# Cross attention of a seven-stage transformer: scores once, exponentials transposed, output normalised in rows and transposed back

**Profiler page.** How to read it: one execution, slowest core, us unless ns; L and a number is a source line. 1 busy time by engine, 2 the same in 40 slices (tenths; PEclk the granted TensorE clock), 3 DMA queues, 4 the chain that set the end, 5 groups by cost and what they waited for, 6 DMA issues and landing times.

```text
span 3382.4 us, 74104 instructions
## 1 busy us (share of the span) xinstructions
PE 2249.1 (66%) x25288; PEld 1811.8 (54%) x25289; DVE 1746.1 (52%) x4405; ACT 1092.1 (32%) x2141; POOL 961.6 (28%) x1140
## 2 busy tenths in 40 slices
PE   4988688888844864999999649532221456666660
PEld 3666487788832552777777536321111235655660
DVE  3565577777763336788888544444445222111125
ACT  2333276777731322222222113121111113323330
POOL 1111310000134352000000033234555515555551
PEclk9899698998957985999999759655555678777775
DMA  1000000000031121000000311200112222222215
GB/s 72 1 0 1 24 15 14 14 14 14 17 105 46 50 66 33 2 0 0 0 0 0 111 48 31 104 20 31 38 39 72 60 65 76 71 71 71 76 52 224
DMA packets 123058, 147.91 MB, mean 44 GB/s; under 512 B 27199, under 2 KB 103547, under 8 KB 121147
## 3 DMA queue, kind: packets, MB, share of 16 engines
q1 hardware_dynamic: 97779, 98.63, 10.0%
q0 software_dynamic: 25088, 46.59, 4.2%
HBM read 90.24 MB, written 59.36 MB: 44 GB/s over the span
## 4 chain that ended last, share of the span: by engine, by line
PE 40%; DVE 23%; issue 17%; another core or an unknown queue 8%; ACT 5%; SPq 2%; POOL 2%; DVEq 2%; DMA 1%; ACTq 0%; POOLq 0%
PE psum L2153 4%; DVE scratch L1274 3%; PE psum L2173 3%; PE psum L819 3%; PE psum L837 3%; PE psum L1374 2%; PE psum L2147 2%; PE psum L1368 2%; PE psum L1395 2%; ACT scratch L926 2%; PE psum L427 1%; DVE scratch L2492 1%; SPq L1950 1%; PE psum L2127 1%
## 5 line engine op out<-in xcount | busy, mean ns | idle before, releaser
L2469 DVE COPY scratch<-psum 88x512 f32<-88x512 f32 (+2 forms) x156 | 107.4, 688 | 568.6 <-remote 287.4
L2000 POOL DMA_INDIRECT m_sorted_x<-scratch x352 | 341.9, 971 | 127.9 <-issue 112.0
L926 ACT ACTIVATE scratch<-psum 128x1024 bf16<-128x1024 f32 x320 | 322.8, 1051 | 25.0 <-PE psum L819 24.1
L2023 POOL DMA_INDIRECT m_y<-xnT,scratch x224 | 220.2, 983 | 354.5 <-ACT xnT L2265 291.3
L2153 PE MATMUL psum<-scratch,xnT 128*128 x784 | 220.9, 436 | 125.9 <-issue 77.9
L819 PE MATMUL psum<-scratch 128*128 128x128 bf16 x2560 | 212.7, 230 | 64.9 <-ACT scratch L926 48.5
L2023 POOL DMA_INDIRECT m_y<-scratch x200 | 196.6, 983 | 176.9 <-ACT scratch L2265 121.7
L837 PE MATMUL psum<-scratch 128*128 128x32 bf16 x7680 | 245.7, 178 | 0.1
L2153 PEld LDWEIGHTS psum<-scratch,xnT 128*128 128x128 f32 x784 | 160.6, 244 | 155.9 <-issue 146.8
L837 PEld LDWEIGHTS psum<-scratch 128*128 128x128 bf16 x7680 | 231.4, 97 | 0.2 <-ACT scratch L926 0.2
L2173 PE MATMUL psum<-scratch 88*128 (+2 forms) x1248 | 190.0, 301 | 60.4 <-ACT scratch L2265 32.1
(11 more groups left out here) (350 smaller groups left out, 5236.4 us busy)
## 6 DMA issues: line engine op xcount, KB each, us to landing
scratch<-m_sorted_x SPq DMA_DIRECT2D x432, 65.0 KB, 1.8
scratch<-m_y SPq DMA_DIRECT2D x16, 1024.0 KB, 6.0
scratch<-in_m_up SPq DMA_DIRECT2D x1, 5808.0 KB
m_sorted_x<-scratch POOLq DMA_INDIRECT x352
m_sorted_x<-in_m_pad SPq DMA_DIRECT2D x83, 65.0 KB
scratch<-scratch SPq DMA_DIRECT2D x32, 168.0 KB, 2.5
scratch<-in_ctx SPq DMA_DIRECT2D x2, 2048.0 KB, 11.1
scratch<-m_y SPq DMA_DIRECT2D x16, 256.0 KB, 2.8
```

The lines of the kernel that those rows point to most:

```text
L926: nc.scalar.activation(oh[n % 4], places_at[n % 2], ACT.Relu).then_inc(rla.sem, 1)
L2000: nc.gpsimd.indirect_dma_start(out=sorted_x, out_offset=bass.IndirectOffsetOnAxis(ap=index[i][:, n:n + 1], axis=0), in_=staged[i][:, n * R ...
L2023: nc.gpsimd.indirect_dma_start(out=y_rows, out_offset=bass.IndirectOffsetOnAxis(ap=y_index[q][:, i:i + 1], axis=0), in_=ys[q % RING][:, i ...
L2469: nc.vector.tensor_copy(hTs[u % 2][0:rows], bank[6 + u % 2][0:rows, :]).then_inc(hc.sem, 1)
```

**Starting point.**

| what | before |
|---|---|
| time, median of 3 (lowest to highest) | 3078.65 us (3078.62 to 3094.9) |
| the profiled execution's own span | 3382.4 us |
| busy in it: PE, PEld, DVE, ACT, POOL | 2249.1, 1811.8, 1746.1, 1092.1, 961.6 us |
| chain that ended last, by engine | PE 40%, DVE 23%, issue 17%, ACT 5% |
| first and last reciprocal of the stage (L1274) | 1374.3 and 1907.3 us |

**Task.**

```python
xn = layernorm(ctx_1024, ln1_w, ln1_b);  ln = layernorm(_layernorm(x), ln2_w, ln2_b)
q = ln @ Wq;  k, v = split(xn @ Wkv)                    # b, 128, 16, 64
q = q * (1.0 + scale[:, None, :, None]) + shift[:, None, :, None]
qk = einsum('bihd,bjhd->bhij', q, k) * 64 ** -0.5
attn = softmax(qk)
x = x + einsum('bhij,bjhd->bihd', attn, v).reshape(b, 128, 1024) @ Wout
```

**Change tried.** Scores are computed once, by `natural`. ScalarE takes the exponential straight from banks 0 and 6, one instruction a head, with the negative maximum as bias and the row's sum as a second output; the factor 64 ** -0.5 is put into the gain and shift of the queries. TensorE transposes the exponentials, raw, to banks 2 and 3 (`turn`), and VectorE copies them to SBUF. `weigh` now has the exponentials as weights and the values as the moving operand, and gives rows of queries in bank 4. VectorE multiplies them by the inverted sums, 8 a half, TensorE transposes the product back into bank 4 (`turn_out`) and ScalarE copies it to where the out-projection reads it. Q and K are projected a step earlier, Q into bank 1 and K into bank 5; V alternates between both. GpSimd's copies of the context move with them. The diff, cut to its core (declarations, renamed counters and the first steps are left out):

```diff
@@ pool
-                p.wait_ge(pj.sem, pj.at(g, 6 * (b - GB + 1)))
-                nc.gpsimd.tensor_copy(cT[:, b * P:(b + 1) * P], cnT[:, ds((g * GB + b) * P, P)]).then_inc(ct.sem, 1)
+        def turn_in(g, b):
+            p.wait_ge(vp.sem, vp.at(g, 2 * (b - GB + 1)))
+            nc.gpsimd.tensor_copy(cT[:, b % GB * P:(b % GB + 1) * P], cnT[:, ds((g * GB + b) * P, P)]).then_inc(ct.sem, 1)
@@ dve
         def row_max(g, b, half):
...
+            v.wait_ge(nat.sem, nat.at(g, 2 * b + half + 1))
             for part in range(2):
+                ins = nc.vector.tensor_reduce(nm[:, heads(b, half, part)], nat_bank[part].rearrange("p (t k) -> p t k", t=4),
+                                              X, ALU.max, negate=True)
+            ins.then_inc(mx.sem, 1)
-        def split_max(g, b, c):
...
-        def normalise(g, b, half, c):
-            v.wait_ge(av.sem, av.at(g, 4 * b + 2 * half + 2))
-            c.link(nc.vector.reciprocal(rsum, bank[5]))
-            v.wait_ge(yd.sem, yd.at(g, b))
-            nc.vector.tensor_tensor(aoT[:, half * GT:(half + 1) * GT], bank[4], rsum, ALU.mult).then_inc(aon.sem, 1)
+        def invert(g, b, half):
+            v.wait_ge(ex.sem, ex.at(g, 2 * b + half + 1))
+            at = b % 2 * H + half * 8
+            nc.vector.reciprocal(share[:, at:at + 8], total[:, at:at + 8]).then_inc(inv.sem, 1)
+        def normalise(g, b, half):
+            v.wait_ge(av.sem, av.at(g, 2 * b + half + 1))
+            v.wait_ge(inv.sem, inv.at(g, 2 * b + half + 1))
+            v.wait_ge(aot.sem, aot.at(g, 2 * b + half))
+            at = b % 2 * H + half * 8
+            by_pair = lambda a: a.rearrange("p (i s e) -> p s i e", s=2, e=DH)
+            nc.vector.tensor_tensor(by_pair(ao), by_pair(bank[4]),
+                                    share[:, at:at + 8].rearrange("p (s i) -> p s i", s=2).unsqueeze(3)
+                                    .to_broadcast([P, 2, 4, DH]), ALU.mult).then_inc(norm.sem, 1)
+        def copy_turned(g, b, half):
+            for part in range(2):
+                v.wait_ge(tp.sem, tp.at(g, 4 * b + 2 * half + part + 1))
+                v.wait_ge(av.sem, av.at(g, 2 * (b - 1) + half + 1))
+                nc.vector.tensor_copy(pT[half][part], turned_bank[part]).then_inc(pc.sem, 1)
-        def step(g, b, c):
...
+        def step(g, b):
             if more(g, b + 1):
                 row_max(g, b + 1, 0)
+            invert(g, b, 1)
+            copy_turned(g, b, 0)
+            if b:
+                normalise(g, b - 1, 1)
+            if more(g, b + 2):
+                scale_q(g, b + 2, 0)
+            if b:
+                update(g, b - 1)
+            if more(g, b + 1):
+                invert(g, b + 1, 0)
+            copy_turned(g, b, 1)
+            normalise(g, b, 0)
             if more(g, b + 1):
                 row_max(g, b + 1, 1)
             if more(g, b + 2):
+                scale_q(g, b + 2, 1)
@@ pe
         def natural(g, b, half):
...
-            t.wait_ge(mx.sem, mx.at(g, 4 * b + 2 * half))
+            t.wait_ge(ex.sem, ex.at(g, 2 * b + half))
...
-        def turn_max(g, b):
-        def turned_scores(g, b, half):
...
+        def turn(g, b, half):
+            t.wait_ge(ex.sem, ex.at(g, 2 * b + half + 1))
+            for part in range(2):
+                t.wait_ge(pc.sem, pc.at(g, 4 * b + 2 * half + part - 1))
+                for i in range(4):
+                    ins = nc.tensor.transpose(turned_bank[part][:, i * P:(i + 1) * P],
+                                              probs_of(b, half, part)[:, i * P:(i + 1) * P], core.ident)
+                ins.then_inc(tp.sem, 1)
         def weigh(g, b, half):
-            t.wait_ge(ex.sem, ex.at(g, 4 * b + 2 * half + 2))
-            t.wait_ge(kvc.sem, kvc.at(g, 4 * b + 4))
+            t.wait_ge(pc.sem, pc.at(g, 4 * b + 2 * half + 2))
+            t.wait_ge(vc.sem, vc.at(g, 2 * b + 2))
             t.wait_ge(aon.sem, aon.at(g, 2 * b + half))
             for i in range(4):
                 for part in range(2):
                     at = b % GB * H * DH + (2 * (half * 4 + i) + part) * DH
-                    nc.tensor.matmul(bank[4][rows(part), i * P:(i + 1) * P], v_rows[:, at:at + DH],
-                                     pT[half][part][:, i * P:(i + 1) * P], start=True, stop=True)
-            for part in range(2):
-                nc.tensor.matmul(bank[5][rows(part), :], ones, pT[half][part], start=True, stop=True).then_inc(av.sem, 1)
+                    out = (2 * i + part) * DH
+                    ins = nc.tensor.matmul(bank[4][:, out:out + DH], pT[half][part][:, i * P:(i + 1) * P],
+                                           v_rows[:, at:at + DH], start=True, stop=True)
+            ins.then_inc(av.sem, 1)
+        def turn_out(g, b, half):
+            t.wait_ge(norm.sem, norm.at(g, 2 * b + half + 1))
+            for i in range(4):
+                ins = nc.tensor.transpose(bank[4][:, i * P:(i + 1) * P], ao[:, i * P:(i + 1) * P], core.ident)
+            ins.then_inc(aot.sem, 1)
+        def project_out(g, b):
+            t.wait_ge(aon.sem, aon.at(g, 2 * b + 2))
+            t.wait_ge(xd.sem, xd.at(g, b))
...
         def step(g, b):
             if more(g, b + 1):
                 natural(g, b + 1, 0)
+            turn(g, b, 0)
+            if more(g, b + 2):
+                project(g, b + 2, Q0, b + 1)
             if b:
+                turn_out(g, b - 1, 1)
+            if more(g, b + 2):
+                project(g, b + 2, K0, b + 1)
+            if b:
+                project_out(g, b - 1)
+            weigh(g, b, 0)
+            turn(g, b, 1)
             if more(g, b + 1):
                 natural(g, b + 1, 1)
+            if more(g, b + 2):
+                project(g, b + 2, Q1, b + 1)
+                project(g, b + 2, K1, b + 1)
+            turn_out(g, b, 0)
+            weigh(g, b, 1)
             if more(g, b + 1):
+                for half in range(2):
+                    project_v(g, b + 1, half, b + 3 if more(g, b + 2) else 0)
@@ act
         def exps(g, b, half):
-            a.wait_ge(st.sem, st.at(g, 4 * b + 2 * half + 2))
-            a.wait_ge(av.sem, av.at(g, 4 * (b - 1) + 2 * half + 2))
+            a.wait_ge(mx.sem, mx.at(g, 2 * b + half + 1))
+            a.wait_ge(tp.sem, tp.at(g, 4 * (b - 2) + 2 * half + 2))
             for part in range(2):
-                nc.scalar.activation(pT[half][part], turned_bank[part], ACT.Exp, scale=SCALE).then_inc(ex.sem, 1)
+                cols = heads(b, half, part)
+                for i in range(4):
+                    ins = nc.scalar.activation(probs_of(b, half, part)[:, i * P:(i + 1) * P],
+                                               nat_bank[part][:, i * P:(i + 1) * P], ACT.Exp,
+                                               bias=nm[:, cols.start + i:cols.start + i + 1],
+                                               accum_out=total[:, cols.start + i:cols.start + i + 1])
+            ins.then_inc(ex.sem, 1)
+        def copy_out(g, b, half):
+            a.wait_ge(aot.sem, aot.at(g, 2 * b + half + 1))
+            a.wait_ge(yd.sem, yd.at(g, b))
+            nc.scalar.activation(aoT[:, half * GT:(half + 1) * GT], bank[4], ACT.Copy).then_inc(aon.sem, 1)
         def step(g, b):
-            exps(g, b, 0)
             if more(g, b + 1):
+                exps(g, b + 1, 0)
+            if b:
+                copy_out(g, b - 1, 1)
+            if more(g, b + 2):
+                copy_k(g, b + 2, 0)
+            if more(g, b + 1):
+                exps(g, b + 1, 1)
+            copy_out(g, b, 0)
+            if more(g, b + 2):
+                copy_k(g, b + 2, 1)
             if more(g, b + 1):
                 copy_v(g, b + 1, 0)
                 copy_v(g, b + 1, 1)
```

More of the change, by code:

```diff
@@ L1175, in stage_attention2, with heads, probs_of @@
     v_rows = arena.take(GB * H * DH)
[L1176 to L1179, removed]
+    nm, total, share = (arena.take(2 * H) for _ in range(3))
+    probs = [arena.take(H * P) for _ in range(2)]
     pT = [[arena.take(GT) for _ in range(2)] for _ in range(2)]
-    rsum = arena.take(GT)
     aoT = arena.take(H * DH)
-    nat_bank, turned_bank = (bank[0], bank[6]), (bank[2], bank[3])
-    Q0, K0, Q1, K1, V0, V1 = range(6)
+    ao = arena.take(GT)
+    nat_bank, turned_bank, proj_bank = (bank[0], bank[6]), (bank[2], bank[3]), (bank[1], bank[5])
+    Q0, K0, Q1, K1 = range(4)
     def columns(t, b):
         return slice(t * GT + b % GB * P, t * GT + (b % GB + 1) * P)
-    w_in, ctx_in, set_, gain_set = (core.sem(f"a2_{n}") for n in ("w_in", "ctx_in", "set", "gain_set"))
+    def heads(b, half, part):
+        at = b % 2 * H + half * 8 + part * 4
+        return slice(at, at + 4)
+    def probs_of(b, half, part):
+        at = (half * 2 + part) * GT
+        return probs[b % 2][:, at:at + GT]
+    w_in, ctx_in, gain_set = (core.sem(f"a2_{n}") for n in ("w_in", "ctx_in", "gain_set"))
     ln_x, x_done = layernorm(core, x, start, dst_t=xnT, t_scale=lnp[:, 2:3], t_bias=lnp[:, 3:4], taken=True, twice=True)
```

(181 more changed lines are left out.)

16 lines of the change are left out of this document (removed).

**After the run.** Slower: a run takes 6.2% more time than it did.

The changed kernel takes 3273.64 us (median of 4 runs, 3268.49 to 3278.61) against 3085.69 us before (median of 4, 3078.62 to 3094.9). The ratio is 1.0618, 95% interval 1.0585 to 1.0651: it is slower by 188 us.

A forecast was written before the change was run, and what follows sets the result against it. TensorE was taken as the limit, busy 474.40 of 480 us; a chain of waits summed to 19.7 to 21.5 us a sample against 16.8, times 32 +93 to +150 us. Expected 3195 us, range 3095 to 3275.

The forecast's parts named there:

- The dearest sum of the forecast: Whole stage: 21.5 us a sample with a price on the row sums, against 16.8, times 32, +150 us.
- the loss is in order: ScalarE copies a turned output only after the next half's exponentials; TensorE's out-projection or next weighing waits for that copy.
- The stretch from the first scores to the second: Next half: scores 1.0, reduction, copies, product 3.4, turn, copy, key projection 1.5, out-projection 1.8, weighing 1.75, turn 0.9 us.
- weighing 1.75, values 1.75 us: TensorE's two blocks behind the exponentials and the 0.6 us copy, after a step's second scores: 1.75 us each.
- the chain of waits: One sample's steps summed from second scores to next scores: 19.7 us, or 21.5 us with a price on row sums.
- Row sums: Eight exponentials with a bias take 2.1 us on ScalarE; row sums may add to each, say 3.4 us.
- TensorE's own work: Second scores 2.7 and sums by ones 1.8 us out, transposes 2.6 us in, weighing dearer: net -1.3, so 15.5 us.
- The price of the weighing: TensorE's 32 weighing records a sample, each loading 128 columns of weights, at 0.107 us: 3.4 us instead of 1.8.
- the rival of 3020 us: Narrow moving operands step faster than 0.107 us, waits hide, TensorE full at about 15 us a sample; faster: chance 0.14.

**Why the prediction was right in direction and short in size.**

The forecast was slower, 3195 us, 3095 to 3275; measured were 3273.64 us, 188 us more than before instead of 116. The upper end of 3275 us is not worked out from anything: the dearest sum of the forecast gives 150 us more, some 3230 us, and no term of it is the one that was missing. That the measured time still lies below 3275 us is owed to the width of the range and not to its working, which is luck.

**Main cause.** In each sample TensorE waits 2.8 us in front of the second weighing, because ScalarE copies the turned output only after eight exponentials of the next sample; and towards the end of that wait, from the third sample on, the granted clock falls from 1.00 to 0.50 (0.53 in the 7 us around the two blocks), so that the weighing and the value projection behind it take 3.43 + 3.36 us instead of the 1.81 + 1.87 us that they take where the clock holds. With that copy alone moved ahead of the exponentials the kernel took 3130.26 us, 1.0187 of before instead of 1.0618: two thirds of the loss. With the order kept and idle TensorE filled with matmuls on constants it took 3178.39 us (1.0340): the clock alone is 2.96 of the 6.61 us a sample.

**Right: the loss is in order.** The forecast said that the out-projection or the weighing would wait for a copy that stands behind the next half's exponentials. The trace shows just this wait in front of the weighing, and moving the copy brought it from 2.82 to 0.86 us. The stretch from the first scores to the second was forecast at 10.35 us and took 10.7 us.

**The step that failed: "weighing 1.75, values 1.75 us", priced at the full clock.** The forecast adds a sample's time up along the chain of waits, and behind the late copy it puts 3.5 us for these two blocks. The kernel before ran this stage at a clock of 1.00, with TensorE idle for 6 of 480 us, and the sum took the clock over although it put long waits into TensorE's program. Behind the wait both blocks ran at half rate and took 6.79 us, 3.3 us a sample more than the sum had for them. With the clock held by matmuls in the wait a sample took 20.64 us, within the 19.7 to 21.5 us of the sum; so the rest of the sum was sound. The Trainium skill, TensorE: Matmul & The Clock Gate, section HAM oscillation — how this bites in real kernels, describes a loop whose wait lowers the clock anew in each pass; this trace agrees from the third sample on, 1.00 before the wait and 0.53 after it, though not in the first, where the clock stayed at 1.00 behind a wait of 2.74 us. Why the first differs was not found.

**Row sums, overpriced.** The forecast allowed 3.4 us for eight exponentials with sums; they take 2.75 us, 2.02 us without the sums. With the sums left out the kernel took 3224.05 us (1.0487). This error lifted the high end of the sum by 0.65 us a sample and so hid a part of what the missing clock term left out.

**Two slips in the sums.** The terms of the chain add up to 19.6 us and, with the price on the row sums, 20.9 us, not 19.7 and 21.5; the sample before took 16.99 us and not 16.8. And TensorE's own work was put at 1.3 us less a sample, 15.5 us, where its terms, 2.7 and 1.8 out, 2.6 and 1.6 in, give 0.3 us less. The traces bear the 0.3 us out: with the clock at 1.00 and the copy ahead, TensorE is busy 415.69 of 480 us, 16.6 us of a sample of 19.17, against 474.40 of 480, 16.8 us of 16.99, before. The price of the weighing was right: two times 16 records in 1.74 to 1.81 us, where the kernel before takes 0.93 us for its 16 (1609.90 to 1610.83). The chain and not this number carried the forecast, but it also gave more room than there was to the rival of 3020 us, in which the waits hide and TensorE runs full: TensorE's own work had next to nothing to give back.

**The rest of the loss.** With the copy ahead a sample is still 2.2 us longer than before, with TensorE's work equal. It is waits again: 1.33 us for VectorE's product, 0.86 and 0.16 us for copies of the output and 0.30 us for a copy of the keys, 2.65 us, against 0.2 us before. Filling the first of them won nothing: with the key projection put ahead of the transposes that wait, on top of the moved copy, the kernel took 3137.95 us and the sample 19.16 us, since the out-projection then waited 1.06 us for its copy. Whether another order or a second pair of score banks would bring the stage under the 16.99 us of before stays open.

**What to carry to other kernels.**

Moving work off an engine that is not the limit buys nothing by itself: VectorE's busy time fell from 13.7 to 9.1 us a sample, and the limit, TensorE, had nearly the same work and new waits. When a change puts a wait into a TensorE program that ran without one, work the sum out a second time with what follows the wait at the lower clock, and let the range hold both. Here a wait of 2.8 us did lower the clock, and that about doubled its cost; waits of up to 1.33 us did not. On an engine with a fixed order, put a short copy that another engine waits for ahead of a long block that nobody waits for yet.

**What the runs showed of the hardware.**

- A wait of 2.8 us in a sample of 23.6 us lowered the granted clock from 1.00 to its lower level, 0.53 on average over the 7 us behind it, in every sample from the third on. With a wait of 2.1 us in 22.0 us it fell too, but in every second sample for a clearly shorter time. Waits of 1.33, 0.86, 0.30 and 0.16 us spread over a sample of 19.2 us left it at 1.00. TensorE's transposes are in all three, so they are not what lowers it.
- A weighing record with 128 columns of f32 weights and 64 moving columns steps in about 0.11 us (16 in 1.74 to 1.81 us), as long as a transpose with 128 moving columns takes (four in 0.44 us); with 64 columns of weights and 128 moving ones, as before, 16 take 0.93 us. So the fewer moving columns did not make it shorter. The Trainium skill, TensorE: Matmul & The Clock Gate, section LDWEIGHTS (loading the stationary operand), has the load take its columns divided by 1.2 in ns; by that 128 columns are an estimated 0.107 us, and the trace agrees.
- The row sum as second output of an exponential is an instruction of its own, ACTIVATION_READ_ACCUMULATOR, 0.19 to 0.25 us long, and lengthens the step from 0.25 to 0.34 us for 128 columns.
